# Attention with the values held still and the probabilities moving, exponentials by head on ScalarE

### Which function is being tuned?

```
q = layernorm(layernorm(x, vid_g, vid_b) @ Wq, q_g, q_b)
k = layernorm(kv_in @ Wk, k_g, k_b)
v = kv_in @ Wv
q, k, v = (split(q) * scale, split(k), split(v))
sim = jnp.einsum('bhid,bhjd->bhij', q, k)
attn = jax.nn.softmax(sim, axis=-1)
out = jnp.einsum('bhij,bhjd->bhid', attn, v)
out = out.transpose(0, 2, 1, 3).reshape(x.shape[0], x.shape[1], INNER)
return out @ Wo + bo
```

### Which lines change?

The exponentials are computed by 12 instructions on ACT, one for each head, straight from PSUM, with the negated maximum as bias and the row sum as a second output of each; VectorE no longer subtracts the maximum from the scores. VectorE then multiplies the 12 blocks of probabilities with the reciprocals of the sums. In the product with the values, a head's 64 value columns are now the weights and the turned probabilities move, so that the result comes out turned, two heads one above the other in 128 partitions of the banks that turn_o used; turn_o, its tile o and the column of sums are gone. The lists of stages are reordered (query ahead of turn_q on TensorE, copy_o last on ACT), and TensorE's list is written out for all tiles, with no loop.

```diff
--- before.py
+++ after.py
@@ -1150,7 +1150,7 @@
...
     h, hT = arena.take(P, D), arena.take(P, D)
-    qn, qT, prob, o, oT = pair(INNER), pair(INNER), pair(HEADS * S), pair(INNER), pair(INNER)
+    qn, qT, prob, oT = pair(INNER), pair(INNER), pair(HEADS * S), pair(INNER)
     pT = arena.take(S, HEADS * P).rearrange("s (h j) -> s h j", h=HEADS)
@@ -1167,7 +1167,8 @@
...
     m.y_dram = nc.dram_tensor("y_dram", [TILES * P, D], F32, kind="Internal").ap()
-    stq, mvq, rq, top, rden = pair(12), pair(2), pair(1), arena.take(P, HEADS), arena.take(P, HEADS)
+    stq, mvq, rq = pair(12), pair(2), pair(1)
+    top, low, total, rden = arena.take(P, HEADS), pair(HEADS), pair(HEADS), arena.take(P, HEADS)
     wq = m.wa.rearrange("p (k n) -> p k n", k=KD)
@@ -1178,7 +1179,7 @@
...
 
-    names = ("st mv v r t1 h xT hT k0 q stq mvq vq rq qg qn qT qTc kb S top sub exp PT PTc PV rden o oT oTc out o1 x3 "
+    names = ("st mv v r t1 h xT hT k0 q stq mvq vq rq qg qn qT qTc kb S top low exp rden pn PT PTc PV oTc out o1 x3 "
              "qscale ldg sty mvy vy ry y yp yT G lg st_x").split()
@@ -1188,10 +1189,6 @@
...
     p_ps = m.bank(6, 2)[:, :, 0:HALF]
-    PVW = DH + 1
-
-    pv_ps = [m.bank(3)[:, 0, 0:6 * PVW].rearrange("p (h e) -> p h e", h=6),
-             m.bank(2)[:, 0, 0:6 * PVW].rearrange("p (h e) -> p h e", h=6)]
 
@@ -1286,8 +1283,13 @@
...
             def exponent(t, p):
-                wait(q["sub"], t + 1)
-                act.activation(prob[p], prob[p], ACT.Exp).then_inc(q["exp"], 1)
+
+                wait(q["low"], t + 1)
+                wait(q["PT"], t * 2 - 2)
+                for j in range(HEADS):
+                    ex = act.activation(prob[p][:, j * S:(j + 1) * S], s_ps[:, j // 6, j % 6 * S:(j % 6 + 1) * S],
+                                        ACT.Exp, bias=low[p][:, j:j + 1], accum_out=total[p][:, j:j + 1])
+                ex.then_inc(q["exp"], 1)
 
@@ -1299,7 +1301,7 @@
...
             def copy_o(t, p):
-                wait(q["oT"], t + 1)
+                wait(q["PV"], t * 2 + 2)
                 wait(q["out"], t - 1)
@@ -1310,8 +1312,8 @@
...
 
-            pipeline(act, [(copy_x, 2), (copy_q, 3), (copy_y, 7), (copy_p(0), 4), (copy_o, 5), (copy_p(1), 4),
-                           (exponent, 3)], TILES, HEAD)
+            pipeline(act, [(copy_x, 2), (copy_q, 3), (copy_y, 7), (copy_p(0), 4), (copy_p(1), 4), (exponent, 3),
+                           (copy_o, 4)], TILES, HEAD)
 
@@ -1344,7 +1346,6 @@
...
                 wait(q["qg"], cap(t + 6))
-                wait(q["o"], cap(t + 3) * 2)
                 wait(q["lg"], t)
@@ -1355,7 +1356,8 @@
...
                     wait(q["qg"], t)
-                wait(q["o"], t * 2 - 4)
+                wait(q["o1"], t - 3)
+                wait(q["lg"], t - 5)
                 for n in range(2):
@@ -1367,7 +1369,7 @@
...
                     wait(q["qTc"], t)
-                wait(q["oTc"], t - 2)
+                wait(q["oTc"], t - 1)
                 for i in range(PAIRS):
@@ -1377,7 +1379,7 @@
...
                 wait(q["kb"], b * 2 + 2)
-                wait(q["sub"], t)
+                wait(q["exp"], t)
 
@@ -1387,7 +1389,7 @@
...
                 def stage(t, p):
-                    wait(q["exp"], t + 1)
+                    wait(q["pn"], t + 1)
                     if not n:
@@ -1399,14 +1401,6 @@
...
 
-            def turn_o(t, p):
-                wait(q["o"], t * 2 + 2)
-                wait(q["qTc"], cap(t + 3))
-                for i in range(PAIRS):
-                    mm = pe.transpose(t_ps[:, i // 3, i % 3 * P:(i % 3 + 1) * P], o[p][:, i * P:(i + 1) * P],
-                                      m.ident)
-                mm.then_inc(q["oT"], 1)
-
             def output(t, p):
@@ -1419,20 +1413,18 @@
...
                     wait(q["PTc"], t * 2 + n + 1)
-                    wait(q["qg"], cap(t + 3))
-                    if n:
-                        wait(q["o1"], t)
-                        wait(q["lg"], t - 2)
+                    wait(q["qTc"], cap(t + 2))
+                    wait(q["oTc"], t)
                     for i in range(6):
-                        mm = pe.matmul(pv_ps[n][:, i, :], pT[:, 6 * n + i, :],
-                                       m.v[:, bass.ds(b, 1), 6 * n + i, :].rearrange("s b e -> s (b e)"),
-                                       start=True, stop=True)
+                        mm = pe.matmul(t_ps[i % 2 * DH:(i % 2 + 1) * DH, n, i // 2 * P:(i // 2 + 1) * P],
+                                       m.v[:, bass.ds(b, 1), 6 * n + i, 0:DH].rearrange("s b e -> s (b e)"),
+                                       pT[:, 6 * n + i, :], start=True, stop=True)
                     mm.then_inc(q["PV"], 1)
...
 
-            pipeline(pe, [(turn_y, 7), (turn_x, 2), (turn_q, 3), (query, 2), (turn_p(0), 4), (turn_o, 5), (scores, 3),
-                          (turn_p(1), 4), (logits, 7), (output, 5), (values(0), 4), (values(1), 4)],
-                     TILES, HEAD)
+            pipeline(pe, [(turn_y, 7), (turn_x, 2), (query, 2), (turn_q, 3), (turn_p(0), 4), (scores, 3), (turn_p(1), 4),
+                          (logits, 7), (output, 5), (values(0), 4), (values(1), 4)],
+                     TILES, TILES)
 
@@ -1476,30 +1468,25 @@
...
 
-            def shift(t, p):
+            def largest(t, p):
 
...
                 wait(q["S"], t + 1)
-                wait(q["sub"], t)
+                wait(q["low"], t)
                 dve.tensor_reduce(top.rearrange("p (n h) -> p n h", n=2), s4, AX.X, ALU.max).then_inc(q["top"], 1)
                 wait(q["top"], t + 1)
-                wait(q["PT"], t * 2 - 2)
-                dve.tensor_tensor(prob[p].rearrange("p (n h s) -> p n h s", n=2, s=S), s4,
-                                  top.rearrange("p (n h) -> p n h", n=2).unsqueeze(3)
-                                  .to_broadcast([P, 2, 6, S]), ALU.subtract).then_inc(q["sub"], 1)
-
-            def average(t, p):
-
-                for n in range(2):
-                    wait(q["PV"], t * 2 + n + 1)
-                    wait(q["o"], t * 2 + n - 1)
-                    dve.reciprocal(rden[:, 6 * n:6 * n + 6], pv_ps[n][:, :, DH]).then_inc(q["rden"], 1)
-                    wait(q["rden"], t * 2 + n + 1)
-                    wait(q["oT"], t - 1)
-                    dve.tensor_tensor(o[p].rearrange("p (n h e) -> p n h e", n=2, e=DH)[:, n],
-                                      pv_ps[n][:, :, 0:DH],
-                                      rden[:, 6 * n:6 * n + 6].unsqueeze(2).to_broadcast([P, 6, DH]),
-                                      ALU.mult).then_inc(q["o"], 1)
+                wait(q["exp"], t - 1)
+                dve.tensor_scalar(low[p], top, -1.0, None, ALU.mult).then_inc(q["low"], 1)
+
+            def divide(t, p):
+
+                wait(q["exp"], t + 1)
+                wait(q["pn"], t)
+                dve.reciprocal(rden, total[p]).then_inc(q["rden"], 1)
+                wait(q["rden"], t + 1)
+                dve.tensor_tensor(prob[p].rearrange("p (h s) -> p h s", s=S),
+                                  prob[p].rearrange("p (h s) -> p h s", s=S),
+                                  rden.unsqueeze(2).to_broadcast([P, HEADS, S]), ALU.mult).then_inc(q["pn"], 1)
 
@@ -1534,8 +1521,8 @@
...
 
-            pipeline(dve, [(stats, 0), (norm_y, 6), (norm, 1), (query_stats, 2), (shift, 3), (query_norm, 2),
-                           (add_out, 5), (keep_logits, 7), (average, 4), (add_x, 5), (stats_y, 5)], TILES, HEAD)
+            pipeline(dve, [(stats, 0), (norm_y, 6), (divide, 4), (norm, 1), (query_stats, 2), (largest, 3),
+                           (query_norm, 2), (add_out, 5), (keep_logits, 7), (add_x, 5), (stats_y, 5)], TILES, HEAD)
 
```

### What does the profiler show before the change?

One profiled execution on the slowest core, in us unless ns is written; L12 is line 12 of the kernel. 1 busy time (PEld: TensorE's weight loads), 2 busy tenths in 40 slices (PEclk: granted clock), 3 DMA queues, 4 the chain that ended last, 5 costly groups with the idle time before them and its releaser, 6 DMA issues. The chain is left out here.

```text
span 930.8 us, 14696 instructions
## 1 busy us (share of the span) xinstructions
PE 701.5 (75%) x4182; PEld 569.8 (61%) x4183; DVE 571.6 (61%) x1541; ACT 301.0 (32%) x521; POOL 312.6 (34%) x442
## 2 busy tenths in 40 slices
PE   4435778455546444999999999229999999999993
PEld 2223344212322222788888888128999999999992
DVE  1369989599999876777777764643334333343331
ACT  4466455366676651333333333000000000000000
POOL 3310000166676643222122110132444444444431
PEclk9775979556565557999999999658999999999997
DMA  6041320500000001000000000765666666566744
GB/s 217 16 115 27 51 36 2 203 0 1 0 0 0 1 0 48 1 24 24 18 18 23 24 18 24 235 231 164 189 172 172 181 190 188 171 175 184 203 117 107
DMA packets 62844, 83.01 MB, mean 89 GB/s; under 512 B 25945, under 2 KB 49705, under 8 KB 62601
## 3 DMA queue, kind: packets, MB, share of 16 engines
q1 hardware_dynamic: 53193, 66.52, 22.6%
q0 software_dynamic: 8448, 13.91, 7.5%
q10 hardware_dynamic: 1152, 1.97, 0.6%
HBM read 71.03 MB, written 13.46 MB: 91 GB/s over the span
## 5 line engine op out<-in xcount | busy, mean ns | idle before, releaser
L1897 PEld LDWEIGHTS banks<-arena,early 128*128 128x128 f32 x1248 | 147.5, 194 | 4.4 <-issue 2.5
L1897 PE MATMUL banks<-arena,early 128*128 128x128 f32 x1248 | 147.9, 277 | 1.9 <-DVE arena L1931 1.3
L1909 PE MATMUL banks<-late,arena 128*128 x624 | 141.2, 379 | 0.8 <-DVE arena L1939 0.8
L1909 PEld LDWEIGHTS banks<-late,arena 128*128 128x128 f32 x624 | 115.5, 190 | 15.3 <-issue 1.2
L1931 DVE TENSOR_TENSOR arena<-banks,arena 128x1024 f32<-128x1024 f32 x39 | 47.8, 1225 | 114.1 <-PE banks L1897 114.1
L1871 ACT ACTIVATE arena<-banks 128x256 f32<-128x256 f32 x39 | 15.0, 384 | 291.1 <-PE banks L1887 291.1
L1859 POOL DMA_INDIRECT sum_dram<-arena x39 | 62.1, 1591 | 27.9 <-POOL arena L1857 27.9
L1939 DVE TENSOR_TENSOR arena<-banks,keep 128x256 f32<-128x256 f32 x39 | 16.6, 425 | 70.0 <-PE banks L1909 70.0
L1850 POOL DMA_INDIRECT arena<-y_dram,arena x39 | 49.2, 1261 | 27.8 <-POOL arena L1848 27.8
L634 PE MATMUL banks<-late,arena 128*77 128x384 f32 x128 | 47.3, 527 | 10.2 <-ACT arena L476 10.2
L1361 PE MATMUL banks<-late,arena 128*128 128x384 f32 x128 | 47.2, 514 | 1.2 <-DVE arena L1499 0.6
(11 more groups left out here) (293 smaller groups left out, 1441.4 us busy)
## 6 DMA issues: line engine op xcount, KB each, us to landing
early<-in_L_ffn_W_dram SPq DMA_DIRECT2D x39, 1024.0 KB, 6.3
late<-in_L_ffn_W_dram SPq DMA_DIRECT2D x8, 1024.0 KB, 11.9
sum_dram<-keep SPq DMA_DIRECT2D x17, 128.0 KB
keep<-in_x_dram SPq DMA_DIRECT2D x4, 512.0 KB, 9.8
arena<-in_L_ffn_w_dram POOLq DMA_DIRECT2D x2, 1024.0 KB, 7.0
y_dram<-keep SPq DMA_DIRECT2D x16, 128.0 KB, 1.7
out_dram<-sum_dram SPq DMA_DIRECT2D x4, 512.0 KB, 5.9
keep<-in_L_ffn_b_dram SPq DMA_DIRECT2D x1, 1024.0 KB, 4.7
```

The source lines that it names most:

```text
L1897: mm = pe.matmul(h_ps[:, j, :], w1[p][:, k, j * P:(j + 1) * P], xT[:, k * P:(k + 1) * P], start=(k == 0), stop=(k == KD - 1))
L1909: mm = pe.matmul(m.bank(5)[:, 0, 0:D], hT[p][:, k * P:(k + 1) * P], w2[:, bass.ds(of[2], 1), k, :].rearrange("p e d -> p (e d)"), start=(k ...
```

### What were the times without the change?

| what | value |
|---|---|
| time, median of 3 runs | 932.07 us (931.24 to 933.59) |
| profiled execution: its time, its span | 932.61 us, 930.8 us |
| busy share of the span: PE, DVE, ACT, POOL | 75%, 61%, 32%, 34% |
| starts of L1487, first to last of 16 tiles | 371.9 us to 563.7 us |
| granted TensorE clock, 393 to 540 us | 1.00 |
| L1281, copy of the turned rows | 384 ns |
| L1499, quotient, 128x384, twice a tile | 0.56 us each |

### What was predicted before the run?

TensorE, busy 21.00 of 21.00 us, bounded the stage before; ScalarE's in-order list was to become the path. A turn going from 13.0 to about 15.1 us adds 2.1 us, 34 us over 16 tiles: 966 us, range 944 to 985.

### Faster or slower?

Slower: a run takes 1.2% more time than it did.

The changed kernel takes 943.65 us (median of 4 runs, 941.21 to 943.91) against 931.79 us before in the same comparison: a ratio of 1.0118, 95% interval 1.0096 to 1.0140. It is slower by 11.9 us. The profiled execution took 941.21 us, with a span of 939.4 us, against 930.8 us.

The account below looks back on a forecast made before the run.

Parts of the forecast that it names:

- ScalarE's copies become the path, query waits for copy_x behind copy_o: ScalarE's in-order list: copy_o behind the exponentials to 12.0 us, copy_x to 12.4, then query 2.7 us.
- An exponential of 77 columns with its sum costs about 0.53 us, twelve 6.3 us: ScalarE: 421 ns plus 187 ns accumulator read, 0.61 us, or about 0.53 with estimated overlap; 6.3 us a tile.
- The exponentials begin about 4.9 us after turn_q: From turn_q's start: 8.75 us before, without query 2.7, turn_o 0.66, subtraction 1.1, but with 0.4 of scores waiting.
- The product with the values costs the same: TensorE's values stage: keeps 24 passes and should cost about the same.
- The prediction's rival: Exponentials every 0.3 us, two heads' products side by side saving 1.3 us: turn 12.5 us, kernel 924 us; faster, chance 0.10.
- turn_o saves 0.66 to 0.8 us, VectorE stays off the path: TensorE's turn loses turn_o, 0.66 to 0.8 us; VectorE loses the subtraction and two quotients, gains one quotient.
- Idle TensorE may cost clock: TensorE idles in each turn, which may cost some granted clock besides; no size given.
- 2.1 us a tile: Next turn_q starts at about 15.1 us against a 13.0 us turn; over 16 tiles 34 us.

### Why the direction was right and the time too high

The prediction said 966 us (944 to 985); the kernel takes 943.65 us, 11.9 us more than before, just under the range.

**The main cause of the slowdown** is the exchange of query (the projection) and turn_q (the transposes of its result) in TensorE's list. It bares copies of ScalarE that the old order hid: copy_x, the copy of the turned rows that query reads, and copy_y, the copy of the rows turned for the logits. In each steady turn of the changed kernel TensorE spends 0.76 us more around turn_x, waiting for copy_x (0.98 us to the next start instead of 0.22), and 1.50 us more behind turn_q, waiting for copy_y (2.19 instead of 0.69). Together 2.26 us are lost, more than the 1.83 us that the change saves on TensorE (0.66 for turn_o, 1.17 in the product with the values). With turn_q alone put back ahead of query the changed kernel took 924.65 us, 7.8 us less than the kernel before, and a turn 11.81 us instead of 13.00; the exchange alone, made in the kernel before, took it from 932.37 to 961.90 us. A second cause adds 7.4 us: in the filling of the pipeline copy_x stands behind the twelve exponentials with no other work for TensorE, and with a single exponential instead of twelve (maximum and sums left out) the changed kernel took 936.24 us. The first turns lose about 8 us with either order, as the run with turn_q put back shows (27.68 us from its first to its third start, 27.42 in the changed kernel, 19.51 before); what they lose to the exponentials was measured with the new order alone. The list written out without a loop and the new place of copy_o were not tested by themselves.

The steps of the prediction:

- *ScalarE's copies become the path, query waits for copy_x behind copy_o.* Right in kind: the wait is there, 0.98 us from turn_x to query in a steady turn where 0.22 were needed.
- *An exponential of 77 columns with its sum costs about 0.53 us, twelve 6.3 us.* This term was mis-sized, and it is the step that carries the miss in the sum. They follow each other every 0.30 us and take 3.8 us a tile. The estimate added two durations, 421 and 187 ns, and took off a small overlap, but a duration in the profile includes time in which the next instruction already runs: the new ones show 347 and 229 ns on average, and still an exponential comes every 0.30 us. In steady turns the twelve end as the product with the values ends, and their length costs nothing: with one exponential, 2.9 us shorter, the turn stayed 13.64 us. The Trainium skill, page "ScalarE: Activation LUTs", section What ACT_TABLE_LOAD costs, has a formula for an ACTIVATE with a bias of one value a row, 280 ns and 0.833 ns for each column, and lets successive ones overlap by 93 ns; worked out for 77 columns it is an estimate of 344 ns for one and 251 ns from one to the next. The trace agrees with the first (347 ns); the 300 ns measured contain the read of the sum besides.
- *The exponentials begin about 4.9 us after turn_q, with 0.4 us of scores waiting for copy_q among it.* Too short: they begin after 6.0 us (417.89 to 423.91). The terms given for it add up to 4.7, not 4.9 us, and the wait that came is another and larger one: turn_p waits 1.5 us for copy_y, which stands behind copy_q in ScalarE's list and reads a bank that turn_p writes. With copy_y ahead of copy_q the kernel took 932.57 us, 11.1 us less, a turn of 12.59 us; with it the predicted small wait of scores appeared, 0.24 us.
- *The product with the values costs the same.* Wrong by 1.17 us a tile: 24 passes take 1.46 us, not 2.63. The count of passes was read rightly, their time was not. With 128 columns of weights and all else the same the stage took 2.68 us, so the narrow weights, which fill only half of the partitions of the result, are the reason. The prediction's rival had the gain and gave as its reason that two halves run side by side. Passes do start in pairs, some 7 ns apart, but with the heads ordered half by half they started one by one at the same mean rate, two in about 109 ns, and the stage took 1.73 us; writing the halves by turns is worth 0.27 us.
- *turn_o saves 0.66 to 0.8 us, VectorE stays off the path.* Both hold; VectorE is busy 14.28 of 21 us.
- *Idle TensorE may cost clock.* In steady turns it did not: the granted clock stayed at 1.00, that is 2.4 GHz, with 16.74 busy us of 21. While the pipeline filled it did: 0.77 between 372 and 393 us against 0.92 before. Behind 5.29 us of idle time a query took 4.6 us, at a granted clock of 0.60, most of it at 1.2 GHz; at full clock it takes 2.85 us. The prediction's sum had no term for the first turns.

In the sum: 2.1 us a tile were predicted, for 16 tiles. The steady turn lost 0.64 us (2.26 for the two waits and 0.21 for slightly longer distances between other stages, less 1.83 saved), turns without copy_y even won (12.46 us against 12.77), and the first two turns lost 7.9 us. Counted as the prediction counts, from one turn_q to the next, a steady turn is 6.0 us to the exponentials, 3.8 for them, 0.7 for copy_o, 0.4 for copy_x and 2.7 for query, 13.65 in all, where the prediction had 4.9, 6.3, 0.8, 0.4 and 2.7. With only the exponentials put right its sum would give a turn of 12.6 us, shorter than the 13.0 before. So the direction was in part luck: exponentials priced 2.5 us too high stood in for a wait for copy_y and for slow first turns that the prediction did not have.

The Trainium skill, page "TensorEngine Tiling (Array Packing)", section Performance Considerations, names this change as a case: where the moving side has 64 columns or fewer, exchange the two operands and place the products in the column halves of the array; its section Theoretical Speedup gives up to twice the speed. The trace agrees in size, 2.63 to 1.46 us, a factor of 1.8 (65 columns moved before, one of them for the sums). The page's section Key Properties says that different tiles can run their weight loads and products in parallel. The trace agrees as far as passes start in pairs some 7 ns apart; yet alternation between the halves mattered by 0.27 us only.

### What carries over to other kernels?

Before moving a stage in an in-order list, write down which copy each stage was covering: here a 2.7 us product between a transpose and its consumer hid two copies, and exchanging the two turned a gain of 7.8 us into a loss of 11.9 us. When a stage waits for a short copy, look where that copy stands in its own engine's list; copy_y had its input a whole query earlier, and setting it ahead of the longer copy of the queries took 11.1 us off. Price a run of short instructions by the distance between starts of back-to-back ones, not by their durations, and look at the first turns by themselves, since work that a steady turn hides is bare there.

### What did the runs show of the hardware?

- With float32 and 77 rows of contraction, 24 passes took 1.46 us (61 ns each) with 64 columns of weights and 128 moving columns, 2.68 us (112 ns) with 128 columns of weights and 128 moving, and 2.63 us with 128 columns of weights and 65 moving. So with wide weights almost doubling the moving columns from 65 to 128 was nearly free, and halving the weights' width almost halved the time. The weight loads show 137 instead of 192 ns.
- Narrow passes that write the two halves of the partitions by turns start in pairs, 5 to 9 ns apart, a pair about every 109 ns; ordered half by half most start singly, 51 to 58 ns apart, and the stage takes 1.73 us (72 ns each). Passes with wide weights start 109 to 113 ns apart. Whether it is the shorter load or the half of the array that makes a narrow pass quick was not told apart.
- The stage ahead of the narrow products took 2.77 us from start to start instead of 2.67, and the two transposes behind them 0.27 instead of 0.22; with wide weights in their place it was 2.68 and 0.22.
- ACTIVATE of 128x77 from PSUM with a bias of one value a row, and the read of its accumulator, come every 0.30 us in a row of twelve, though the records add up to 0.52 us and more.
